# A decoder layer on eight cores: tile 3's stacked keys and queries are sent ahead of the rows of b1, b2 and the inner norm

## The chip, the cores and the metric

One Trainium2 chip, 8 of its cores. Every core runs the same program on its own eighth of the batch and none talks to another. A core has five engines: TensorE (PE: matmuls, with PEld its weight loads), VectorE (DVE), ScalarE (ACT), GpSimd (POOL) and SyncE (SP), which here only issues transfers. The metric is the device time in microseconds of the slowest core.

## The reference

64 sequences of 64 tokens with 256 features go through a layer with a norm after each part:

```
x = _layernorm(x + _L0_attn_ref(x, Wq, Wkv, Wo, bo))
x = _layernorm(x + _L0_xattn_ref(x, ctx_2048, Wq, bq, Wk, bk, Wv, bv, Wo, bo))
x = _layernorm(x + _L0_ffn_ref(x, w1, b1, ln_g, ln_b, w2, b2))
```

The first attention masks every score alike (each allowed pair gets -1e9), so that it is a mean of the values. The second is over channels: sequence position and feature change roles, with 8 heads of 8 channels over 256 positions, rotary positions on queries and keys, softmax and an output projection:

```
scores = jnp.einsum('bhtc,bhsc->bhts', q, k) / math.sqrt(K_CH)
p_attn = jax.nn.softmax(scores, axis=-1)
out = jnp.einsum('bhts,bhsc->bhtc', p_attn, v)
```

The feed-forward part is built of two ternary linear maps with quantised inputs, 256 to 1024 and back:

```
def bitlinear158(x, w, b):
    xq = act_quant(rms_norm(x))
    wq = weight_quant(w)
    return jnp.einsum('bsd,od->bso', xq, wq) + b
h = jax.nn.silu(bitlinear158(x, w1, b1))
h = jax.nn.gelu(h, approximate=False)
h = layer_norm(h, ln_g, ln_b)
return bitlinear158(h, w2, b2)
```

## The kernel before

A core has 8 sequences, as 4 tiles of 128 partitions (two sequences each). For each tile t the second attention scores 16 pairs of head and sequence (PAIRS), four pairs at a time: a set, of which a tile has 4. The order of the work is written out by hand for each engine, and the engines meet at semaphores.

Keys and queries are split in float16 into a high and a low half (k_parts and q_parts, two rows of 256 per partition), by VectorE for tile 0's queries and by POOL for all else (split_k, split_q). A matmul of a set reads a stack of four slots: partitions s, s + 4, s + 8, ... of k_stack[t] hold slot s, which is the high or the low half as K_PART and Q_PART say. The stacks are filled by SP: stack_part sends one copy for each slot, 64 KB from on-chip memory to on-chip memory, so that a tile has 4 copies for k_stack and 4 for q_stack. Each waits in SP's program for its half (k_high, k_low, q_high, q_low). TensorE starts a tile (attention, L713 in score_set) after a wait on k_stacked[t] and q_stacked[t].

A tile on TensorE is: for each of its sets, the 8 score matmuls (L713), something that fills the gap (fill: an output projection of the tile before, or a turn of tokens), and the weighing of the set before (weigh, L730), which needs the exponentials that ScalarE makes of the scores (L500, two for each set). In tile 3 that filling work is turn_tokens(0) (L777) and tile 2's turn_o, turn_back and project_out. After tile 3 comes up(0) (L793 and L795): the first map of the feed-forward part for tile 0. It adds b1 by a matmul with b1_rows, 9 rows on 9 partitions, and so waits for b1_spread.

Four other inputs are sent by SP in the same queue. b1 is loaded early and split by POOL into three bfloat16 parts (split_b1); 9 copies (L310) turn these parts into the rows b1_rows. b2 (L311), ln_g (L312) and ln_b (L313) are loaded from device memory and spread over all partitions: 128 KB, 512 KB and 512 KB. Their readers are POOL's add_b2(0) (L410), VectorE's centre_hidden(0) (L1197) and hidden_norm(0) (L1205). On POOL, power2(1) (L403), which VectorE's second_norm(1) (L1162) waits for, stands behind add_b2(0).

SP's order: the loads that the start needs and w1; then for each tile the 4 key copies and the 4 query copies; w2 and b1 between keys and queries of tile 1; the b1 rows, b2, ln_g and ln_b after tile 2; then tile 3's copies; then the outputs.

Of the kernel before, what the change touches and what calls it, by code (L numbers as in the profile page):

```python
# [28 lines left out]
P = 128  # L29
# [18 lines left out]
PARTS = 3  # L48
# [10 lines left out]
def build(nc, x, ctx_in, attn_w, qk_w, rope, vo_w, bo_attn, w1t, w2t, b1, ln_g, ln_b, b2, out):  # L59
    with ExitStack() as stack:  # L60
        def sb(name, shape, dt=F32):
            return stack.enter_context(nc.sbuf_tensor(name, shape, dt))

        def sem(name):
            return stack.enter_context(nc.semaphore(name))
# [4 lines left out]
        def per_tile(name, shape, dt=F32):  # L70
# [23 lines left out]
        b1_parts = sb("b1_parts", [P, PARTS, KCH], BF16)  # L94
        b1_left = sb("b1_left", [P, PARTS - 1, KCH])
        b1_rows = sb("b1_rows", [PARTS * PARTS, INNER], BF16)
# [3 lines left out]
        ln_g_s, ln_b_s = sb("ln_g_s", [P, INNER]), sb("ln_b_s", [P, INNER])  # L100
        b2_s = sb("b2_s", [P, DIM])
# [75 lines left out]
        b1_loaded, ln_g_loaded, ln_b_loaded, b2_loaded = (  # L177
            sem(n) for n in ("b1_loaded", "ln_g_loaded", "ln_b_loaded", "b2_loaded"))
# [7 lines left out]
        b1_split, b1_spread, u_split, eye_b16_made = (sem(n) for n in ("b1_split", "b1_spread", "u_split", "eye_b16_made"))  # L186
# [84 lines left out]
        @block.sync  # L271
        def _(sp):
            rest = slice(1, TILES)
            sp.dma_start(x_s[:, 0, :], x[:, 0, :]).then_inc(x_loaded[0], 16)
            def load_attn_w(i):
                sp.dma_start(attn_w_s[:, i, :, :].rearrange("p m n -> p (m n)"),
                             attn_w[:, 2 * DIM * i:2 * DIM * i + 2 * DIM]).then_inc(attn_w_loaded[i], 16)

            load_attn_w(0)
            sp.dma_start(ctx_s[:, 0, :], ctx_in[:, 0, :]).then_inc(ctx_loaded[0], 16)  # L280
            sp.dma_start(qk_w_s[:, :], qk_w).then_inc(qk_w_loaded, 16)
            load_attn_w(1)
            sp.dma_start(bo_row[:, :], bo_attn.partition_broadcast(1)).then_inc(bo_attn_loaded, 16)
            sp.dma_start(rope_s[:, :, :], rope).then_inc(rope_loaded, 16)
            sp.dma_start(vo_w_s[:, :], vo_w).then_inc(vo_w_loaded, 16)
            sp.dma_start(ctx_s[:, rest, :], ctx_in[:, rest, :]).then_inc(ctx_loaded[1], 16)
            sp.dma_start(x_s[:, rest, :], x[:, rest, :]).then_inc(x_loaded[1], 16)
            sp.dma_start(w_raw[:, 0, :], w1t).then_inc(w_loaded[0], 16)

            def stack_part(parts, part, made, t, slots, stack, stacked):  # L290

                sp.wait_ge(made, t + 1)
                for s in range(SLOTS):
                    if slots[s] == part:
                        sp.dma_start(stack[s::SLOTS, :, :], parts[t][:, part, :]).then_inc(stacked[t], 16)

            for t in range(TILES):
                stack_part(k_parts, 0, k_high, t, K_PART, k_stack[t], k_stacked)
                stack_part(k_parts, 1, k_low, t, K_PART, k_stack[t], k_stacked)
                if t == 1:  # L300

                    sp.dma_start(w_raw[:, 1, :], w2t).then_inc(w_loaded[1], 16)
                    sp.dma_start(b1_s[:, :], b1).then_inc(b1_loaded, 16)
                stack_part(q_parts, 0, q_high, t, Q_PART, q_stack[t], q_stacked)
                stack_part(q_parts, 1, q_low, t, Q_PART, q_stack[t], q_stacked)
                if t == 2:
                    for row in range(PARTS * PARTS):
                        if row == 0:
                            sp.wait_ge(b1_split, 2 * PARTS - 1)
                        sp.dma_start(b1_rows[row:row + 1, :], b1_parts[:, row % PARTS, :]).then_inc(b1_spread, 16)  # L310
                    sp.dma_start(b2_s[:, :], b2.partition_broadcast(P)).then_inc(b2_loaded, 16)  # L311
                    sp.dma_start(ln_g_s[:, :], ln_g.partition_broadcast(P)).then_inc(ln_g_loaded, 16)  # L312
                    sp.dma_start(ln_b_s[:, :], ln_b.partition_broadcast(P)).then_inc(ln_b_loaded, 16)  # L313
            for t in range(TILES):
                sp.wait_ge(out_made, t + 1)
                sp.dma_start(out[:, t, :], finished[t][:, :]).then_inc(stored[t], 16)
            for t in range(TILES):
                sp.wait_ge(stored[t], 16)
# [1121 lines left out]
```

## Time and profile before

| | |
|---|---|
| median of 3 runs (lowest to highest) | 117.97 us (117.96 to 119.62) |
| the profiled execution | 118.43 us |
| span of its slowest core, core 0 | 116.7 us |
| spans of the other cores | 108.5 to 115.7 us |
| busy on core 0: PE, DVE, ACT, POOL | 72%, 62%, 62%, 46% of the span |
| longest waits of PE on core 0 | 5.4 us for ACT's `shared`, 4.5 us for the transfer into `q_stack` |

The busy shares are means over stages that differ much. A wait in the trace is the idle time of an engine just before an instruction, with what ended it in brackets. The span is the time from the first to the last instruction of a core; the execution's time has 1.73 us more than core 0's span.

### The profile page before, as it was taken

To read this page: it belongs to the slowest core of one execution; us is meant where nothing else is said; L and a number is where in the kernel's file an instruction comes from. 1 tells how busy PE (TensorE), PEld (TensorE's weight loads), DVE (VectorE), ACT (ScalarE), POOL (GpSimd) and SP (SyncE) were. 2 spreads that over 40 slices of the span, in tenths; PEclk is the share of its full clock that TensorE was granted. 3 is DMA by queue.
4 is the path that set the end of the run, shared out by engine and by line. 5 is a ranking of instruction groups with operands and counts; after the bars stand their busy time and mean duration, and the time that the engine had idled before them with its cause. 6 is when DMAs were issued, how large, how long until landed. Compare 5 with 4: busy or idle time off the path is not lost. (4 is left out here: it accounts for less than half of the span.)

```text
span 116.7 us, 2118 instructions; the slowest of 8 cores (108.5 to 116.7 us)
## 1 busy us (share of the span) xinstructions
PE 84.5 (72%) x704; PEld 53.5 (46%) x704; DVE 72.1 (62%) x216; ACT 72.9 (62%) x110; POOL 53.3 (46%) x110
## 2 busy tenths in 40 slices
PE   4959999986699789797059999987739320588800
PEld 4956898862244454443024533543525210476500
DVE  1010759779959612497205695287959786999880
ACT  5001127859489989979037389649991999769200
POOL 8602269634685395028200074017687238840340
PEclk9996799999679999999855589999996785559975
DMA  3999933239332121048900000000000000000022
GB/s 67 157 202 276 324 146 98 60 93 303 108 99 65 46 28 11 17 149 122 277 20 6 0 0 0 6 0 3 0 0 0 0 0 0 0 0 0 6 89 97
DMA packets 8654, 8.39 MB, mean 72 GB/s; under 512 B 2241, under 2 KB 7362, under 8 KB 8386
## 3 DMA queue, kind: packets, MB, share of 16 engines
q1 hardware_dynamic: 8642, 8.23, 26.7%
q8 instruction: 7, 0.11, 0.4%
q14 instruction: 5, 0.04, 0.2%
HBM read 5.59 MB, written 0.52 MB: 52 GB/s over the span
## 5 line engine op out<-in xcount | busy, mean ns | idle before, releaser
L500 ACT ACTIVATE probs<-score 128x1024 f32<-128x1024 f32 x32 | 31.3, 1039 | 10.4 <-PE score L713 10.3
L730 PE MATMUL pv<-probs,v_cols 128*32 128x256 f32 x256 | 19.7, 431 | 2.3 <-ACT probs L500 1.6
L630 PE MATMUL score<-ones_mean 128*128 128x128 f32 x54 | 11.8, 381 | 1.5 <-DVE mean_block L1268 1.5
L630 PEld LDWEIGHTS score<-ones_mean 128*128 128x128 f32 x54 | 10.9, 288 | 2.6 <-DVE mean_block L1268 1.5
L730 PEld LDWEIGHTS pv<-probs,v_cols 128*32 128x32 f32 x256 | 7.4, 118 | 10.2 <-issue 4.0
L713 PE MATMUL score<-q_stack,k_stack 32*128 32x256 f16 x128 | 7.4, 305 | 5.0 <-DMA q_stack<-q_parts 4.5
L399 POOL TENSOR_TENSOR rstd<-var,minus_half 128x1 f32<-128x1 f32 x8 | 4.6, 572 | 10.3 <-DVE var L1015 10.3
L359 POOL TENSOR_SCALAR u_parts<-u_col 128x3 bf16<-128x3 f32 x4 | 1.1, 285 | 17.8 <-DVE u_col L1179 17.8
L822 PE MATMUL misc<-ternary,shared 128*128 128x256 f16 x16 | 2.9, 345 | 5.4 <-ACT shared L550 5.4
L713 PEld LDWEIGHTS score<-q_stack,k_stack 32*128 32x128 f16 x128 | 2.2, 95 | 9.5 <-DMA k_stack<-k_parts 4.9
L403 POOL TENSOR_TENSOR rstd<-var,minus_half 128x2 f32<-128x2 f32 x4 | 2.8, 704 | 7.5 <-DVE var L1156 7.5
L524 ACT ACTIVATE w_raw<-score,scale 128x1024 f32<-128x1024 f32 x4 | 4.5, 1118 | 2.6 <-PE score L795 2.6
L333 POOL TENSOR_TENSOR x_s<-x_s,bo_attn_s 128x256 f32<-128x256 f32 x4 | 3.0, 782 | 5.7 <-ACT bo_attn_s L567 4.9
L743 PE MATMUL misc<-vo_w_s,o_raw 128*128 128x72 f32 x32 | 5.3, 317 | 0.5 <-DVE y L1148 0.3
L1205 DVE SCALAR_TENSOR_TENSOR w_raw<-hz,rstdh,ln_b_s 128x1024 f32<-128x1024 f32 x4 | 5.1, 1277 | 0.7 <-POOL rstdh L399 0.7
L743 PEld LDWEIGHTS misc<-vo_w_s,o_raw 128*128 128x128 f32 x32 | 4.7, 225 | 1.7 <-ACT o_raw L506 0.8
L1197 DVE SCALAR_TENSOR_TENSOR hz<-w_raw,mean_h,ln_g_s 128x1024 f32<-128x1024 f32 x4 | 5.0, 1282 | 0.6 <-POOL mean_h L381 0.6
L795 PE MATMUL score<-ternary,xq_t 128*128 128x512 f16 x16 | 5.3, 414 | 0.0
L480 ACT COPY v_cols<-score 128x128 f32<-128x128 f32 x8 | 1.8, 280 | 5.6 <-PE score L679 5.6
L1188 DVE TENSOR_SCALAR xq_t<-misc 128x256 f16<-128x256 f16 x2 | 0.6, 292 | 7.4 <-PE misc L778 7.4
L416 POOL TENSOR_SCALAR w_raw<-w_raw,w_inv 128x1024 f32<-128x1024 f32 x4 | 4.4, 1125 | 1.4 <-DVE w_step L1123 1.4
L1208 DVE TENSOR_REDUCE toph<-w_raw 128x1 f32<-128x1024 f32 x4 | 4.9, 1220 | 0.1
(170 smaller groups left out, 211.3 us busy)
## 6 DMA issues: line engine op xcount, KB each, us to landing
w_raw<-w1t SPq DMA_DIRECT2D x1, 1024.0 KB, 10.9
k_stack<-k_parts SPq DMA_DIRECT2D x16, 64.0 KB, 1.9
q_stack<-q_parts SPq DMA_DIRECT2D x16, 64.0 KB, 2.1
w_raw<-w2t SPq DMA_DIRECT2D x1, 1024.0 KB, 5.9
attn_w_s<-attn_w SPq DMA_DIRECT2D x2, 256.0 KB, 5.1
ln_g_s<-ln_g SPq DMA_DIRECT2D x1, 512.0 KB, 7.5
ln_b_s<-ln_b SPq DMA_DIRECT2D x1, 512.0 KB, 8.9
out<-x SPq DMA_DIRECT2D x4, 128.0 KB, 2.5
```

The source lines that it names most:

```text
L399: nc.gpsimd.tensor_tensor(rstd[:, t:t + 1], var[:, t:t + 1], minus_half[:, :], ALU.pow).then_inc(done, 1)
L416: nc.gpsimd.tensor_scalar(raw, raw, w_inv[:, i:i + 1], ROUND32, ALU.mult, ALU.add).then_inc(w_round, 1)
L500: nc.scalar.activation(probs[n % RING][:, :, :], score[n % SCORE_PAIRS][:, :, :], ACT.Exp, scale=SCALE).then_inc(exped, 1)
L524: nc.scalar.activation(hidden[t], pair[:, :, :].rearrange("p a n -> p (a n)"), ACT.Silu, scale=scale1[:, t:t + 1]).then_inc(silu_made, 1)
L630: nc.tensor.matmul(bank[:, 0:P], ones_mean[:, :], ones_mean[:, :], start=True, stop=True)
L713: last = nc.tensor.matmul(bank, k_stack[t][rows, j, keys], q_stack[t][rows, j, :], start=True, stop=True)
L730: last = nc.tensor.matmul(pv[ROWS * i:ROWS * i + ROWS, j // 2, :], v_cols[t][:, half, QUAD * j + i, :], weights, start=(half == 0 and j % ...
L743: last = nc.tensor.matmul(misc[:, at:at + PAIRS // 2 * V_COLS], o_raw[b][:, P * half:P * half + P], used_rows, start=True, stop=True)
L795: last = nc.tensor.matmul(pair[:, half, :], xq_t[t][:, m, :], w1q[:, m, columns], start=False, stop=(m == 1))
L1197: nc.vector.scalar_tensor_tensor(hz[t % 2][:, :], hidden[t], mean_h[:, t:t + 1], ln_g_s[:, :], ALU.subtract, ALU.mult).then_inc(hz_made, 1)
L1205: nc.vector.scalar_tensor_tensor(hy[t], hz[t % 2][:, :], rstdh[:, t:t + 1], ln_b_s[:, :], ALU.mult, ALU.add).then_inc(hy_made, 1)
L1208: nc.vector.tensor_reduce(toph[:, t:t + 1], hy[t], AX.X, ALU.max, apply_absolute_value=True).then_inc(toph_made, 1)
```

## The change

The block that sends the nine b1 copies, b2, ln_g and ln_b moves from inside the loop over the tiles (after tile 2) to behind the loop (after tile 3). Nothing else differs; lines below it move up by one.

```diff
@@ -303,14 +303,13 @@
                 stack_part(q_parts, 0, q_high, t, Q_PART, q_stack[t], q_stacked)
                 stack_part(q_parts, 1, q_low, t, Q_PART, q_stack[t], q_stacked)
-                if t == 2:
-                    for row in range(PARTS * PARTS):
-                        if row == 0:
-                            sp.wait_ge(b1_split, 2 * PARTS - 1)
-                        sp.dma_start(b1_rows[row:row + 1, :], b1_parts[:, row % PARTS, :]).then_inc(b1_spread, 16)
-                    sp.dma_start(b2_s[:, :], b2.partition_broadcast(P)).then_inc(b2_loaded, 16)
-                    sp.dma_start(ln_g_s[:, :], ln_g.partition_broadcast(P)).then_inc(ln_g_loaded, 16)
-                    sp.dma_start(ln_b_s[:, :], ln_b.partition_broadcast(P)).then_inc(ln_b_loaded, 16)
+            for row in range(PARTS * PARTS):
+                if row == 0:
+                    sp.wait_ge(b1_split, 2 * PARTS - 1)
+                sp.dma_start(b1_rows[row:row + 1, :], b1_parts[:, row % PARTS, :]).then_inc(b1_spread, 16)
+            sp.dma_start(b2_s[:, :], b2.partition_broadcast(P)).then_inc(b2_loaded, 16)
+            sp.dma_start(ln_g_s[:, :], ln_g.partition_broadcast(P)).then_inc(ln_g_loaded, 16)
+            sp.dma_start(ln_b_s[:, :], ln_b.partition_broadcast(P)).then_inc(ln_b_loaded, 16)
```

SP's queue around tile 3, as the difference of the two programs; the k_stack and q_stack rows are tile 3's eight copies (`b_rows` are the b1 rows, `b_s` is b2).

```order
-L310 DMA b_rows<-b_parts 1x128x8 x9
-L311 DMA b_s<-b 128x256
-L312 DMA ln_g_s<-ln_g 128x1024
-L313 DMA ln_b_s<-ln_b 128x1024
 L295 DMA k_stack<-k_parts 32x4x256 x4
 L295 DMA q_stack<-q_parts 32x4x256 x4
-L316 DMA out<-x 128x256 x4
+L309 DMA b_rows<-b_parts 1x128x8 x9
+L310 DMA b_s<-b 128x256
+L311 DMA ln_g_s<-ln_g 128x1024
+L312 DMA ln_b_s<-ln_b 128x1024
```

The twelve other transfers now stand behind tile 3's eight, ahead of the outputs.

On POOL, in the program after the change: the steps of tile 0's tokens after its second norm and what follows them. The row with `b2_loaded` is add_b2(0), and the next one is power2(1).

```order
L358 TENSOR_SCALAR u_parts<-u_col 128x3 [waits u_made]
L362 TENSOR_TENSOR u_left<-u_col,u_parts 128x1 [waits u_split]
L358 TENSOR_SCALAR u_parts<-u_left 128x3 [waits u_split]
L362 TENSOR_TENSOR u_left<-u_left,u_parts 128x1 [waits u_split]
L358 TENSOR_SCALAR u_parts<-u_left 128x3 [waits u_split]
L409 TENSOR_TENSOR tokens<-tokens,b_s 128x256 [waits b2_loaded,xq_made]
L402 TENSOR_TENSOR rstd<-var,minus_half 128x2 [waits ms2_made]
```

No row moved on POOL; what its wait on `b2_loaded` stands for is now issued later in SP's queue.

## Rows read from the trace of the kernel before

**Rows 1.** The cores: span, mean granted TensorE clock

```profile
core 0: 116.7 us, clock 0.849
core 1: 112.3 us, clock 0.872
...
core 3: 113.0 us, clock 0.874
core 4: 115.7 us, clock 0.862
...
core 6: 108.5 us, clock 0.888
core 7: 112.6 us, clock 0.911
```

**Rows 2.** TensorE's timeline, core 0: start, us, instructions [idle before, releaser]

```profile
59.52 0.62 PE L713 MATMUL score<-q_stack,k_stack 32*128 32x256 f16 x8 [4.47 <-DMA q_stack<-q_parts]
```

**Rows 3.** The same at tile 3's first scores, cores 4 and 3

```profile
56.80 0.62 PE L713 MATMUL score<-q_stack,k_stack 32*128 32x256 f16 x8 [5.07 <-DMA q_stack<-q_parts]
...
57.64 0.41 PE L713 MATMUL score<-q_stack,k_stack 32*128 32x256 f16 x8 [1.38 <-DMA q_stack<-q_parts]
```

**Rows 4.** Waits of TensorE, core 7: us in total, times, longest

```profile
PE score L713 <- DMA q_stack<-q_parts: 1.5, 1, 1.5
```

**Rows 5.** Windows, cores 0, 6, 4, 3, 5: us, PE PEld DVE ACT POOL busy, PEclk, DMA

```profile
59.52:71.17 11.65, 11.47 (x112) 5.25 (x112) 7.17 (x21) 7.79 (x11) 2.78 (x6) 0.64 0.01 1
...
54.24:63.02 8.78, 7.96 (x111) 3.92 (x112) 7.40 (x25) 8.29 (x12) 3.25 (x8) 1.00 0.01 2
...
56.80:68.91 12.11, 12.10 (x111) 5.35 (x112) 6.96 (x20) 8.19 (x11) 2.77 (x6) 0.59 0.01 1
...
57.64:66.09 8.45, 7.89 (x111) 3.92 (x111) 6.25 (x19) 7.78 (x11) 2.88 (x7) 1.00 0.01 2
...
56.11:65.80 9.69, 9.35 (x112) 4.15 (x112) 6.26 (x19) 7.80 (x11) 2.17 (x6) 0.82 0.01 2
```

**Rows 6.** SP's timeline, core 0, from the b1 copies on

```profile
40.25 6.88 SPq L310 DMA_DIRECT2D b_rows<-b_parts  x9
47.17 1.25 SPq L311 DMA_DIRECT2D b_s<-b  x1
...
49.41 3.99 SPq L295 DMA_DIRECT2D k_stack<-k_parts  x4
53.45 2.61 SPq L295 DMA_DIRECT2D q_stack<-q_parts  x4
```

**Rows 7.** POOL's timeline, core 0

```profile
38.83 0.67 POOL L350 TENSOR_TENSOR q_parts<-q,q_parts 128x256 f16<-128x256 f32 x1
...
54.70 0.72 POOL L410 TENSOR_TENSOR tokens<-tokens,b_s 128x256 f32<-128x256 f32 x1
56.46 0.71 POOL L403 TENSOR_TENSOR rstd<-var,minus_half 128x2 f32<-128x2 f32 x1 [1.04 <-DVE var L1156]
```

**Rows 8.** Transfers, core 0: k_stack's, q_stack's, then w1's and b2's issue (KB, us to landing)

```profile
DMA to landing us min/median/max: 1.9/1.9/7.7
...
DMA to landing us min/median/max: 1.9/2.1/4.7
...
w_raw<-w1t SPq DMA_DIRECT2D x1, 1024.0 KB, 10.9
...
b_s<-b SPq DMA_DIRECT2D x1, 128.0 KB, 4.9
```

**Rows 9.** Transfers of core 0, 53 to 56 us, then 56 to 58.4 us

```profile
DMA packets 122, 0.44 MB, mean 147 GB/s; under 512 B 14, under 2 KB 14, under 8 KB 122
...
DMA packets 1108, 0.67 MB, mean 279 GB/s; under 512 B 129, under 2 KB 1061, under 8 KB 1108
```

**Rows 10.** VectorE's timeline, core 0: the first reader of ln_g

```profile
83.15 2.48 DVE L1197 SCALAR_TENSOR_TENSOR hz<-w_raw,mean_h,ln_g_s 128x1024 f32<-128x1024 f32 x2
```

**Rows 11.** VectorE's timeline, core 6: tile 1's second norm

```profile
58.80 0.40 DVE L1162 TENSOR_SCALAR tokens<-y,mv,rstd 128x256 f32<-128x256 f32 x1
```

## The prediction

> **What bounds the kernel now.** The spans of the cores come first: the metric is the slowest core, core 0 with 116.7 us, then core 4 with 115.7, while core 6 needs 108.5 for the same program [rows 1]. So the question is what cores 0 and 4 have that core 6 lacks. The waits of TensorE answer it: on core 0 the first score matmul of tile 3 starts at 59.52 after 4.47 us of idleness ended by a transfer into q_stack [rows 2]; on core 4 the same wait is 5.07 us and on core 3 1.38 us [rows 3], on core 7 1.5 us [rows 4], and core 6 doesn't have it.
>
> The windows show a second loss behind the wait. I call "tile 3" the stretch from its first score matmul to the first matmul of up(0). It takes 11.65 us on core 0, with a mean granted clock of 0.64 of full speed: much of it is at the lower level of 1.2 GHz [rows 5]. On core 6 it takes 8.78 us at 1.00, the level of 2.4 GHz. TensorE had been idle before it on core 0 and not on core 6. Core 4 repeats it: 12.11 us at 0.59. Core 3 idled shortly and kept 1.00 [rows 5].
>
> Why the transfer is late is seen in SP's queue. The nine copies of b1's parts take SP from 40.25 to 47.13, b2 the next 1.25 us, and with the two loads of ln_g and ln_b tile 3's key copies are issued only at 49.41 and its query copies from 53.45 to 56.06 [rows 6]. They were ready long before: POOL ends q's low half of tile 3 at 39.50 [rows 7]. Once issued they are slow too. A key copy usually lands 1.9 us after its issue, at worst 7.7; a query copy 2.1, at worst 4.7 [rows 8]. Packets say what is ahead: from 53 to 56 us 122 packets carried 0.44 MB, 3.6 KB each, which are the loads; from 56 to 58.4 us 1108 packets carried 0.67 MB, 605 bytes each, and these are mostly the stack copies, whose rows have 512 bytes [rows 9]. The copies wait behind 1 MB of inner norm rows whose first reader on VectorE starts at 83.15 [rows 10].
>
> **The change, part by part.** No instruction is added or removed. Eight stack copies of tile 3 move ahead of nine b1 copies, b2, ln_g and ln_b in one queue.
>
> *Tile 3's stacks.* They are issued 49.41 - 40.25 = 9.16 us earlier. The key copies start at 40.25. Four copies took 3.99 us here with the queue full and the query copies 2.61 [rows 6]; I take 2.6 for each four, as nothing large is ahead of them now, so the last is issued by 45.4. With 2.1 us to landing they are in SBUF at 47.5. From both sides: 1.9 us gives 47.3; the full-queue 3.99 us for each four and the worst 7.7 us give 40.25 + 8 + 7.7 = 55.9. TensorE wants them at 59.52 - 4.47 = 55.05 on core 0. At the usual values there are 7 us in hand, at the worst 0.9 us are missing. I take no wait.
>
> *The stall and its clock.* On core 0 the wait of 4.47 us goes, and tile 3 takes core 6's 8.78 us and not 11.65, a further 2.87: together 7.34, so 109.4 us. On core 4 it is 5.07 + (12.11 - 8.78) = 8.40: 115.7 becomes 107.3. What limits tile 3 then is ScalarE with its eight exponentials: it is busy for 8.29 of core 6's 8.78 us [rows 5], so it can't get much shorter.
>
> *But another core is slowest then.* Core 3 loses only its 1.38 us of wait. Its tile 3 took 8.45 us [rows 5] because exponentials had drained during the wait; unstalled I give it 8.78, 0.33 more. 113.0 - 1.38 + 0.33 = 111.95. Core 7: 112.6 - 1.5 + 0.33 = 111.4. Core 1 had 112.3 before [rows 1], which bounds it. The new span is therefore about 112.0, 4.7 us less and not 7.3.
>
> *The rows of b1, later.* All that is now behind the stacks moves by the 5.2 us of eight copies. The last b1 copy is issued at about 52.3 and, with the 4.9 us of the b2 load behind it as an upper bound, has landed by 57.2. The reader is up(0), at 55.05 + 8.78 = 63.8 on core 0. 6.6 us in hand: cost nothing; tile 3's scores hide it.
>
> *b2, later.* Issued at 52.4, landed 4.9 us later [rows 8]: 57.3. Its reader is not harmless: POOL's addition for tile 0, now at 54.70 [rows 7], starts at 57.3 and ends at 58.0, and behind it on POOL stands the power for tile 1's second norm (0.71 us, now at 56.46 [rows 7]), which VectorE needs. That norm starts on core 6 at 58.80 [rows 11], which is 4.56 us after tile 3's start at 54.24 [rows 5], as it stands behind VectorE's scaling of tile 2's output. On core 0 that is 59.6; the power is ready at 58.7. 0.9 us in hand: cost nothing, but this is the thinnest cover of the change. Below, 0; above, with w1's landing time of 10.9 us [rows 8], the longest of any load, b2 lands at 63.3, which is 6.0 later and 5.1 past the cover.
>
> *ln_g and ln_b, later.* With 10.9 us to landing they are there by 65; VectorE reads them from 83.15 now [rows 10], and from 75.8 where core 0's 7.34 us are gone. Nothing. Their traffic meets no other transfer of weight any more.
>
> *Sum.* The profiled execution took 118.43 us with a span of 116.7, so 1.73 lie outside. 112.0 + 1.73 = 113.7. That execution lies 0.46 above the median of 117.97, and against the median I forecast 117.97 - 4.7 = **113.3 us**.
>
> **The rivals.**
> *Clock (chance 0.05).* With the gaps closed, all eight cores work on scores at the same time, so the chip could hold the clock below full speed in tile 3. Core 5's tile 3 had a mean clock of 0.82 and took 9.69 us [rows 5], 0.91 over 8.78; on core 3 that gives 114.2. Against it: cores 3 and 6 ran tile 3 at 1.00 while others ran theirs. The Trainium skill ("TensorE: Matmul & The Clock Gate", Part 1) says that a die whose cores, from the third on, run dense matmuls at once is held to a reduced clock. By that rule this rival would be the likely one; the trace doesn't bear it out where tile 3 ran unstalled.
>
> *A clock drop stays on the slowest core (0.08).* Another pause could still drop the clock there; price 2.87 us on core 3: 116.2. Core 6, which has no wait, shows none in this stretch.
>
> *Everything follows core 0 (0.06).* If core 3's lateness was chance, the slowest core may be near 109.4: 117.97 - 7.3 = 110.7.
>
> *The change doesn't do what it says (0.04).* The copies could be late for their own sake. Then the time stays at 118.0. It needs over 55.05 - 45.4 = 9.6 us to landing; the longest was 7.7, behind 1 MB.
>
> *Slower (0.03).* b2 late. POOL sits in the addition, the power for tile 1 is late, then VectorE's norm, the two ternary weight steps and tile 2's sum behind it, then TensorE. Beyond the 0.9 us of cover each microsecond could cost one. It takes back core 3's 4.7 us only if b2 lands after 57.3 + 0.9 + 4.7 = 62.9. A landing of 10.9 us, at 63.3, gives 118.4; to be slower by over 2% it must land after 65.3, 13 us after its issue.
>
> **How the numbers follow.** The forecast has 0.74: 113.3, and 112.2 to 114.6 for itself, since the tails of the cores after tile 3 differ by about a microsecond. The range takes in the clock rival's 114.2 and reaches from 111.6 to 115.6; out of it lie the full gain of core 0, most of the second rival, and the last two: somewhat under 2 in 10. About 2% is what a measurement of this kernel can tell from no change; that puts the border at 115.6. Faster: forecast, clock, core 0's full gain and a little of the second rival, 0.87. Within 2%: rest of the second, the change without effect, a mild b2 delay, 0.10. Slower: 0.03.
>
> **What would show each step.** SP's timeline: tile 3's copies issued from about 40.3 to 45.5 and landing in about 2 us. TensorE: no wait on a stack in tile 3 on any core, tile 3 in about 8.8 us at a clock of 1.00 on the slowest core. POOL: the b2 addition about 2.6 us later, and VectorE's norm of tile 1 not waiting for a power. Spans: cores 0 and 4 lose 7 to 8 us, core 6 nothing, and a core that hardly stalled is the slowest. The forecast is wrong if up(0) waits for b1's rows, if tile 3 stays at a mean clock under 0.9, or if the cores after the change start tile 3 later than before without having waited.

## The result, and the profile after

| | before | after |
|---|---|---|
| median | 117.97 us (117.91 to 119.62, 4 runs) | 113.73 us (113.09 to 114.84, 4 runs) |
| profiled execution | 118.43 us | 113.19 us |
| span of the slowest core | 116.7 us (core 0) | 111.4 us (core 3) |
| spans of all cores | 108.5 to 116.7 us | 108.2 to 111.4 us |

The ratio is 0.963, with a 95% interval from 0.955 to 0.971: faster. The ratio comes from the fast executions alone, those in which neither group of four cores (a die) ran longer at a lower clock, while the medians are over all. The forecast was 113.3 us. On the chips of three later sessions the kernel before took 117.59, 119.94 and 120.25 us, and on the last two of them the kernel after took 113.44 and 113.84, so the gain differs with the session while the time after hardly does.

The cores after the change, as in [rows 1]:

```profile
core 0: 111.2 us, clock 0.888
core 1: 110.4 us, clock 0.875
...
core 3: 111.4 us, clock 0.860
core 4: 108.8 us, clock 0.870
...
core 6: 109.1 us, clock 0.887
core 7: 110.4 us, clock 0.906
```

The spans of cores 0 and 4 shrank by 5.5 and 6.9 us, that of core 3 by 1.6, that of core 6 not at all. The spread over the cores shrank from 8.2 to 3.2 us. SP's queue on core 0, which answers to [rows 6]:

```profile
40.27 2.54 SPq L295 DMA_DIRECT2D k_stack<-k_parts  x4
42.85 2.54 SPq L295 DMA_DIRECT2D q_stack<-q_parts  x4
45.43 6.83 SPq L309 DMA_DIRECT2D b_rows<-b_parts  x9
52.31 0.59 SPq L310 DMA_DIRECT2D b_s<-b  x1
```

Tile 3's copies go out from 40.27 to 45.39, as forecast. TensorE's timeline on core 0 then has no wait for a stack, against 4.47 us in [rows 2]:

```profile
54.81 1.07 PE L729 MATMUL pv<-probs,v_cols 128*32 128x256 f32 x16 [0.32 <-ACT o_raw L505]
55.81 0.41 PE L712 MATMUL score<-q_stack,k_stack 32*128 32x256 f16 x8
56.56 1.07 PE L729 MATMUL pv<-probs,v_cols 128*32 128x256 f32 x16 [0.34 <-ACT probs L499]
```

And the windows of tile 3, core 0 and then core 3 (us, busy times of PE, PEld, DVE, ACT, POOL, granted clock, DMA share, GB/s), where [rows 5] had 11.65 us at 0.64 on core 0:

```profile
55.81:64.68 8.87, 7.97 (x116) 3.92 (x112) 7.63 (x25) 8.38 (x12) 3.84 (x7) 1.00 0.32 130
...
57.02:65.89 8.87, 7.97 (x115) 3.92 (x112) 7.49 (x25) 8.38 (x12) 4.21 (x8) 1.00 0.34 127
```

All eight cores take 8.86 or 8.87 us for tile 3 at a clock of 1.00, the level of 2.4 GHz. On cores 0 and 3 ScalarE is busy for 8.38 us of it, so little is left to gain in this stretch.

b2 is the place where the margin was thin. POOL on core 0, as in [rows 7]:

```profile
58.71 0.99 POOL L409 TENSOR_TENSOR tokens<-tokens,b_s 128x256 f32<-128x256 f32 x1 [3.15 <-DMA b_s<-b]
59.67 0.89 POOL L402 TENSOR_TENSOR rstd<-var,minus_half 128x2 f32<-128x2 f32 x1
```

The norm that needs this power starts 4.82 us after tile 3's start, where [rows 11] had 4.56 us on core 6:

```profile
60.63 0.41 DVE L1161 TENSOR_SCALAR tokens<-y,mv,rstd 128x256 f32<-128x256 f32 x1
```

POOL waits 3.15 us for b2 and its power ends at 60.56, 0.07 us before VectorE starts: the forecast 0.9 us of cover was nearly gone. Tile 3's 8.87 us show no cost of it here.

### The profile page after: what moved, and what is told of

Its sections match the earlier page's. It is cut to its first block and busy times, and to the rows that moved or that the text cites. A ratio compares the mean times of both kernels' runs of the same rounds, so it can differ in the third digit from the quotient of the medians.

```text
span 111.4 us, 2118 instructions; the slowest of 8 cores (108.2 to 111.4 us)
## 1 busy us (share of the span) xinstructions
PE 81.2 (73%) x704; PEld 52.6 (47%) x704; DVE 72.0 (65%) x216; ACT 72.8 (65%) x110; POOL 53.6 (48%) x110
## 5 line engine op out<-in xcount | busy, mean ns | idle before, releaser
L729 PE MATMUL pv<-probs,v_cols 128*32 128x256 f32 x256 | 18.0, 400 | 2.8 <-ACT probs L499 1.9
L712 PE MATMUL score<-q_stack,k_stack 32*128 32x256 f16 x128 | 6.8, 280 | 0.6 <-issue 0.6
L402 POOL TENSOR_TENSOR rstd<-var,minus_half 128x2 f32<-128x2 f32 x4 | 3.5, 867 | 6.2 <-DVE var L1155 6.2
L685 PE MATMUL misc<-tokens,qk_w_s 128*128 128x256 f32 x16 | 4.9, 435 | 0.0
L742 PE MATMUL misc<-vo_w_s,o_raw 128*128 128x72 f32 x32 | 4.4, 280 | 0.7 <-DVE y L1147 0.3
L541 ACT ACTIVATE abs_dump<-w_raw 128x1024 f32<-128x1024 f32 x4 | 4.2, 1053 | 0.9 <-DVE w_raw L1204 0.8
```

Of the source, the lines that this page charges most:

```text
L685: last = nc.tensor.matmul(misc[:, DIM * i:DIM * i + DIM], w, tokens[t][:, :], start=True, stop=True)
L712: last = nc.tensor.matmul(bank, k_stack[t][rows, j, keys], q_stack[t][rows, j, :], start=True, stop=True)
L729: last = nc.tensor.matmul(pv[ROWS * i:ROWS * i + ROWS, j // 2, :], v_cols[t][:, half, QUAD * j + i, :], weights, start=(half == 0 and j % ...
```

## The experiments

The theory: tile 3's copies are late because they share the path with 1 MB of inner norm rows and are issued after nine b1 copies; the pause that follows also lowers TensorE's clock for tile 3. Rivals: the time of issue alone is to blame, or the bytes alone; the low clock has another cause; and, later, the queue's order against the shared engines.

### ln_g and ln_b alone behind the stacks

```diff
+            sp.dma_start(ln_g_s[:, :], ln_g.partition_broadcast(P)).then_inc(ln_g_loaded, 16)
+            sp.dma_start(ln_b_s[:, :], ln_b.partition_broadcast(P)).then_inc(ln_b_loaded, 16)
             for t in range(TILES):
                 sp.wait_ge(out_made, t + 1)
```

(The same two lines are taken from behind b2.)

> The kernel before with ln_g and ln_b alone sent behind tile 3's stacks; the nine b1 copies and b2 stay ahead. My theory (the copies wait in SP's queue behind 1 MB of inner norm rows, and their own issue is late too): the first key copy is issued at about 48.5 on a core like core 0 instead of 49.4, the last query copy is out by 53.6 and lands 2.1 us later, at 55.7, against the 55.05 at which TensorE wants it. A wait of 0 to 0.7 us is left, no clock drop, 113.7 to 114.5 us. Rival (the 9 us that SP spends on issuing are what makes them late, the bytes ahead don't matter): only 1 us of 9.2 is won, waits of 3 to 4 us stay on the slow cores, 116 to 117.5 us.

113.57 us (113.38 to 115.07), against 117.59 (115.11 to 120.53) before on this chip. No core waits for a stack, and the clock of tile 3 is 1.00 everywhere. The copies were still issued late, the last ones at 48.7 to 53.2 us: a late issue alone doesn't make TensorE wait, it takes the megabyte ahead as well. The same kernel again, beside the whole change on another chip:

> The kernel before with ln_g and ln_b alone sent behind tile 3's stacks, again, beside the whole change on one chip. If the rest of the change (b1 copies and b2 behind too) adds nothing, the two are within 0.5 us; if the thin margin of the stacks matters in the timed runs, this one is 0.5 to 1 us slower than the whole change.

115.02 us (113.38 to 117.21) beside 113.84 (112.34 to 114.92). The medians are 1.2 apart, but the ranges overlap, so the times alone settle nothing. The trace shows what is thin. On core 2 (SP's copies, then TensorE's first scores of tile 3):

```profile
51.95 2.54 SPq L295 DMA_DIRECT2D q_stack<-q_parts  x4
```

```profile
55.91 0.41 PE L713 MATMUL score<-q_stack,k_stack 32*128 32x256 f16 x8 [1.03 <-DMA q_stack<-q_parts]
```

The last copy is out at 54.49 behind the b1 copies, and two cores wait 1.03 us. With the whole change it was out at 45.39 on core 0, 9 us earlier.

### The b1 copies alone behind the stacks

```diff
+            for row in range(PARTS * PARTS):
+                if row == 0:
+                    sp.wait_ge(b1_split, 2 * PARTS - 1)
+                sp.dma_start(b1_rows[row:row + 1, :], b1_parts[:, row % PARTS, :]).then_inc(b1_spread, 16)
             for t in range(TILES):
                 sp.wait_ge(out_made, t + 1)
```

(The same four lines are taken from ahead of b2.)

> The kernel before with the nine b1 copies alone sent behind tile 3's stacks; b2, ln_g and ln_b stay ahead. My theory: the stacks are still behind 1.1 MB, but all of it is issued 6.9 us earlier, so the last query copy lands by about 53.5 even with the slow 4.7 us to landing: no wait of TensorE, 113.2 to 114.2 us. Rival (the bytes ahead alone decide): TensorE still waits 2 us or more on several cores and the time stays above 116 us.

114.67 us (113.36 to 116.21): the median is 0.5 above my range and below the rival's 116. The traced execution is the longest, 116.21, and its slowest core, core 4, began tile 3 at 57.40 without a wait, so what made it slow isn't the stacks. In the trace no core waits for a stack and tile 3 runs at 1.00. SP's queue on core 0, then how long all of its key copies took to land (us: least, median, most):

```profile
41.39 0.43 SPq L308 DMA_DIRECT2D ln_g_s<-ln_g  x1
41.86 0.43 SPq L309 DMA_DIRECT2D ln_b_s<-ln_b  x1
42.34 4.81 SPq L295 DMA_DIRECT2D k_stack<-k_parts  x4
47.19 2.58 SPq L295 DMA_DIRECT2D q_stack<-q_parts  x4
```

```profile
DMA to landing us min/median/max: 1.8/2.1/8.2
```

A key copy still took 8.2 us to land (7.7 in [rows 8]), so behind the loads the copies are as slow as before. They just start early enough. In these first traces either part of the change removes the wait alone, so the gains don't add up.

### Half a megabyte more ahead

The load of ln_g is sent twice, once into a tile that nobody reads (the lines that make the tile and its semaphore are left out here):

```diff
+                    sp.dma_start(spare_s[:, :], ln_g.partition_broadcast(P)).then_inc(spare_loaded, 16)
                     sp.dma_start(ln_g_s[:, :], ln_g.partition_broadcast(P)).then_inc(ln_g_loaded, 16)
```

> The kernel before with one more load of ln_g (512 KB, into a tile that nobody reads) ahead of tile 3's stacks: the suspected cost made half as large again. My theory: 0.5 MB at the 147 to 170 GB/s of the loads adds 3.0 to 3.5 us to the landing of the stacks on every core, and as the waits grow past 3 us on most cores the clock falls on them too. Core 3, 113.0 before, would get 113.0 + 3.3 + 3.3 = 119.6, core 0 116.7 + 3.3 = 120.0: 121 to 122.5 us. Rival (the copies are late for their own sake or by SP's time of issue): under 0.7 us more, 118 to 118.8 us.

122.9 us (120.6 to 125.91), 5.3 above the kernel before (115.11 to 120.53) and 0.4 above my range. All eight cores wait for a stack, 2.3 to 7.5 us, and all eight lose clock in tile 3. Core 1:

```profile
61.15 0.62 PE L717 MATMUL score<-q_stack,k_stack 32*128 32x256 f16 x8 [4.77 <-DMA q_stack<-q_parts]
```

```profile
61.15:72.79 11.64, 11.31 (x112) 5.17 (x112) 7.23 (x22) 7.79 (x11) 2.78 (x6) 0.66 0.01 1
```

In the trace of the kernel before it had waited 2.1 us and kept its clock; now it waits 4.77 and its tile 3 takes 11.64 us. That is the cost made larger in both of its parts. My working by core was off, though: core 3, put at 119.6, waited 2.34 us and took 113.4.

### The loads from another queue

```diff
+            nc.gpsimd.dma_start(ln_g_s[:, :], ln_g.partition_broadcast(P)).then_inc(ln_g_loaded, 16)
+            nc.gpsimd.dma_start(ln_b_s[:, :], ln_b.partition_broadcast(P)).then_inc(ln_b_loaded, 16)
             for i in range(2):
                 for part in range(2):
                     round_weights(i, part)
```

(Here and in the next run the two lines are taken out of SP's queue.)

> The kernel before with ln_g and ln_b issued by GpSimd ahead of its weight rounding (at about 41 us), and nothing else moved: the stacks are still behind the b1 copies and b2 in SP's queue, and the 1 MB moves in about the same stretch or up to 7 us earlier, but from another queue. Theory: what holds the stacks is their place in one queue; off that queue they land in 2 to 3 us and the wait of TensorE is under 1 us, 113.7 to 114.8 us. Rival (the transfers share the engines' bandwidth, whichever queue): if the 1 MB is still moving at 50 to 56 us, the copies take 5 us or more and the time stays at 117 to 118 us. When the loads move tells which of the two the run speaks for.

113.71 us (112.16 to 115.09), one wait for a stack, 0.54 us on core 0. But it tells nothing of the queue: POOL issued the loads at 40.0 and 40.7, and this is core 0 from 42 to 48 us, and then from 48 to 56 (packets, MB, share of the engines):

```profile
q0 software_dynamic: 265, 0.95, 59.4%
q1 hardware_dynamic: 1183, 0.05, 22.3%
```

```profile
q1 hardware_dynamic: 1265, 0.62, 64.2%
```

The megabyte had moved by 48 us, before most of the stack copies came (SP issued them from 46.33 to 54.73). So the loads were put behind the weight rounding:

```diff
             for i in range(2):
                 for part in range(2):
                     round_weights(i, part)
+            nc.gpsimd.dma_start(ln_g_s[:, :], ln_g.partition_broadcast(P)).then_inc(ln_g_loaded, 16)
+            nc.gpsimd.dma_start(ln_b_s[:, :], ln_b.partition_broadcast(P)).then_inc(ln_b_loaded, 16)
```

> The kernel before with ln_g and ln_b issued by GpSimd behind its weight rounding, at about 45.5 us, so that their 1 MB moves at 47 to 53 us while SP's eight copies of tile 3 (issued 46.5 to 54) move too, from another queue. Theory of one queue's order: the copies no longer stand behind the loads and each lands in 2 to 3 us, so that TensorE waits under 0.7 us, 113.5 to 114.8 us. Rival (shared bandwidth): copies and loads slow each other down, the last copies still land in 5 to 7 us, waits of 2 to 4 us stay on some cores, and the time is 116 to 118 us.

117.49 us (115.25 to 119.06), against 112.34 to 114.92 for the kernel after the change on the same chip and 112.16 to 115.09 for the same loads 6 us earlier on another. Seven cores wait, 0.2 to 2.3 us, and two of them, cores 0 and 5, take 11.2 us for tile 3. Core 0's first scores, and its queues from 50 to 56 us:

```profile
58.32 0.41 PE L713 MATMUL score<-q_stack,k_stack 32*128 32x256 f16 x8 [2.30 <-DMA q_stack<-q_parts]
```

```profile
q0 software_dynamic: 248, 0.90, 56.3%
q1 hardware_dynamic: 372, 0.18, 36.3%
```

My expectation of under 0.7 us falls: with the loads in GpSimd's queue, SP's queue is held up too. But its 0.18 MB must not be read as stack copies. 172 of its 372 packets are under 512 B, and b2, which still stands ahead of the stacks there, makes up 0.13 MB. On core 0 b2 took 8.2 us to land and a key copy behind it up to 9.1. With the loads behind the stacks, on the same chip, it was 3.8 us and at most 2.8. Over all cores the slowest key copy took 4.8 to 9.1 us here and 2.7 to 4.0 there.

How much of this is the copies' place behind a slow b2, and how much is sharing of their own, this run doesn't separate. Nor do the core's own loads explain all of it: in the run with the earlier loads b2 took 7.2 us on core 0, though the loads were through by 48 us. The Trainium skill ("DMA: Bandwidth & Descriptors", Queues, rings and completion order) says that a DMA engine takes turns between queues packet by packet. The trace agrees in that both queues move in the same stretch; whose packet followed whose, these counts don't show.

### The pause and the clock

Two kernels are built on top of the change, so that the stacks are never late. In the first, TensorE waits for ln_g ahead of tile 3:

```diff
                 pe.wait_ge(q_stacked[t], 16 * SLOTS)
+                if t == TILES - 1:
+                    pe.wait_ge(ln_g_loaded, 16)
```

> The kernel after the change, with TensorE waiting for ln_g's landing (about 61 us) before tile 3: a pause of about 4 to 5.5 us is put back on every core, with no transfer of the stacks late. My theory (an idle TensorE also loses its full clock for most of tile 3, 2.9 us on top of the wait): tile 3 takes 11.5 to 12.2 us at a mean clock of 0.6 to 0.7 on the cores with the long pause, and the time is 113.7 + 4.5 + 2.9 = 120 to 122 us. Rival (the low clock of cores 0 and 4 came with the transfers' traffic or by chance, not by the pause): tile 3 keeps 8.5 to 8.8 us at 1.00, 118 to 119 us.

In the second it does warming matmuls ahead of that wait:

```diff
+                if t == TILES - 1:
+                    pe.wait_ge(exped, 22)
+                    warm_up(16, score[0][:, 0, :])
+                    pe.wait_ge(ln_g_loaded, 16)
```

> The same wait before tile 3, but TensorE works through it: 16 warming matmuls (4.1 us at the 0.256 us that one took before) into a score bank that is overwritten afterwards, then the wait for ln_g. My theory: the clock stays at 1.00 and tile 3 takes 8.5 to 8.8 us; the pause itself stays, 113.7 + 4.5 = 117.5 to 119 us, about 3 us under the unfilled one. Rival (the pause isn't what drops the clock): both take the same time.

121.58 us (119.29 to 122.37) and 120.86 us (117.83 to 123.47). The medians are 0.7 apart with wide ranges, and the traced executions 1.75 (119.58 and 117.83), so my 3 us can't be read from the times, and the second median lies above my range of 117.5 to 119. The traces are clear. With the bare pause, core 0 (timeline, then the window of tile 3):

```profile
60.56 0.62 PE L712 MATMUL score<-q_stack,k_stack 32*128 32x256 f16 x8 [4.59 <-DMA ln_g_s<-ln_g]
```

```profile
60.56:72.20 11.64, 11.55 (x111) 5.25 (x111) 7.07 (x21) 7.78 (x11) 2.77 (x6) 0.63 0.04 14
```

With the pause filled, core 6 (the 16 warming matmuls stand as 32 in the trace):

```profile
55.48 3.83 PE L629 MATMUL score<-ones_mean 128*128 128x128 f32 x32
60.11 0.40 PE L712 MATMUL score<-q_stack,k_stack 32*128 32x256 f16 x8 [0.80 <-DMA ln_g_s<-ln_g]
```

```profile
60.11:68.56 8.45, 7.90 (x112) 3.92 (x112) 6.25 (x19) 7.79 (x11) 2.17 (x6) 1.00 0.08 33
```

Seven cores of the first paused 1.95 to 5.2 us and took 10.8 to 12.1 us for tile 3 at 0.59 to 0.68. All eight of the second took 8.44 or 8.45 us at 1.00, though they started tile 3 as late. No stack was late in either, so it is the idle TensorE that loses the clock, and it costs 2.4 to 3.7 us on top of the wait.

### b2 ahead of the b1 copies

```diff
+            sp.dma_start(b2_s[:, :], b2.partition_broadcast(P)).then_inc(b2_loaded, 16)
             for row in range(PARTS * PARTS):
```

(The line is taken from behind the loop.)

> The kernel after the change with b2 sent ahead of the nine b1 copies (still behind tile 3's stacks). GpSimd's wait for b2 (3.15 us on core 0, 1.3 to 2.4 on others) goes, as b2 lands about 6 us earlier, at 52. My theory: that wait was covered, the time stays within 0.3 us of the kernel after the change, 113.3 to 114.2 us. Rival (the cover was used up, and GpSimd's late power for tile 1's norm costs time on the slowest core): 0.3 to 0.6 us faster, near 113.2 us.

114.25 us (113.01 to 115.13). POOL's wait for b2 is gone on all cores. The median is 0.8 above that of the kernel after the change, where I had allowed 0.3. Beside it on the same chip the kernel after the change, as it is:

> The kernel after the change as it is, beside the others on the same chip. 113.1 to 114.3 us, as it was measured first; no core waits for a stack in tile 3.

113.44 us (113.01 to 116.84). The ranges overlap and show no difference. But in this traced execution VectorE's norm of tile 1 did wait for the power on four cores, 0.34 to 1.30 us. In a third trace of the same kernel it waited 1.57 us on core 0 and 2.02 on core 6:

> The kernel after the change as it is, as the measure for the other runs on this chip: 113.1 to 114.3 us.

113.84 us (112.34 to 114.92). Core 6 there, POOL first:

```profile
61.20 0.74 POOL L409 TENSOR_TENSOR tokens<-tokens,b_s 128x256 f32<-128x256 f32 x1 [5.54 <-DMA b_s<-b]
```

```profile
62.64 0.41 DVE L1161 TENSOR_SCALAR tokens<-y,mv,rstd 128x256 f32<-128x256 f32 x1 [2.02 <-POOL rstd L402]
```

Its tile 3 still took 8.87 us, and its rest after tile 3 45.94 us, within the 45.5 to 47.5 of all cores. If the late norm cost anything, it is less than this spread lets one see.

### What makes a core the slowest now

Core 3, the slowest in the trace after the change, began tile 3 at 57.02 us, the other seven at 52.43 to 55.94. It was late at the start already. TensorE's timeline:

```profile
9.90 1.22 PE L932 MATMUL score<-bo_row,ones_row 1*128 1x256 f32 x2 [3.19 <-DMA bo_row<-bo_attn]
```

On the kernel after the change, the 1 KB row of the first attention's bias is sent second:

```diff
             sp.dma_start(x_s[:, 0, :], x[:, 0, :]).then_inc(x_loaded[0], 16)
+            sp.dma_start(bo_row[:, :], bo_attn.partition_broadcast(1)).then_inc(bo_attn_loaded, 16)
```

> The kernel after the change with the 1 KB row of the first attention's bias sent second and not sixth at the start. In the kernel after the change the first bias addition of GpSimd starts between 8.6 us (core 5, span 108.2) and 11.7 us (core 3, span 111.4): what is slowest now looks like a core whose first loads came late, and TensorE waits 0.2 to 3.2 us for this row. Theory: with the row early the wait goes on all cores, the slowest start moves forward by 1 to 2 us, and the time is 112.0 to 113.0 us. Rival (the row is one of several loads that are late together; the next one, the weights of the attention or the context, takes its place): within 0.4 us of the kernel after the change, 113.2 to 114.2.

113.46 us (113.06 to 113.58), against 113.84 (112.34 to 114.92) on the same chip: the rival. No core waits for the row, but six wait for the weights of the first attention (attn_w), core 1 the longest:

```profile
10.30 2.08 PE L662 MATMUL misc<-attn_w_s,vmean 128*128 128x256 f32 x4 [2.03 <-DMA attn_w_s<-attn_w]
```

It doesn't beat the change by anything that can be measured.

## Why the prediction was right, and where its steps were off

**What bounds it.** Right on cores 0 and 4: the wait ended by q_stack, and a low clock behind it. The late landing was read as copies that wait behind the loads in one queue. That is too narrow: with the loads in POOL's queue seven cores waited. The megabyte holds them up when it moves at the same time, from either queue; how it does so is left open.

**Stacks.** 40.3 to 45.4 was forecast, 40.27 to 45.39 measured, and no core waits.

**The stall and its clock.** The wait is gone and tile 3 takes 8.87 instead of the 8.78 us taken from core 6. The pair with the pause, empty and filled, shows that an idle TensorE before tile 3 causes a loss of this size. But core 0's span fell by 5.5 us, not by 7.34, and core 4's by 6.9, not 8.40. Core 0 began tile 3 at 55.81 and not at 55.05, and what follows tile 3 took 46.52 us, not 45.53. The starts of tile 3 and the rests after it differ by a microsecond and more between executions, which I had only for the range.

**Another core is slowest.** Right, and it was what brought the sum near: core 3 with 111.4 us, forecast 111.95. That the two are so close is partly luck: core 3 began tile 3 at 57.02 and not at 56.26, tile 3 took 0.09 us more than put down, and the rest 45.51 us where it had been 46.91. It was luck too that core 3 was the one: in the five executions on record of this first measurement the slowest cores were 3, 3, 7, 5 and 6. The forecast of 4.7 us less compares with 5.3 in the profiled spans and 4.24 in the medians.

**b1's rows.** No wait of up(0) in any trace after the change.

**b2.** The mis-sized term. Issue to landing was put at 4.9 us, and b2's landing at 57.3. On core 0 it took 6.3 us and POOL started at 58.71; on the other cores it took 4.5 to 5.8. On core 6 of the third trace it was issued only at 54.6, took 6.5 us, and POOL started at 61.20. The forecast sign "VectorE's norm of tile 1 not waiting for a power" therefore held in the first trace, with 0.07 us to spare, and failed in the other two, on four cores and on two. On core 0 POOL's two instructions also took 0.99 and 0.89 us for 0.72 and 0.71. My rule for the slower rival, that each microsecond beyond 0.9 could cost one, isn't what happened: 2.02 us late cost nothing that the trace shows.

**The rivals.** The clock rival fell in the traces: all eight cores ran tile 3 at 1.00 together. The full gain of core 0, the change without effect, and the slower case didn't come.

## What to carry to other kernels

Before ordering transfers, list for each the time of its first reader, and let what is read next go first; large loads for a later stage can hold up another queue's transfers too. Look at all cores: a gain on the slowest ends at the next slowest one. And count with a pause of TensorE the slower matmuls that may follow it, on core 0 here 2.87 us on top of 4.47.

## What was not expected

- Taking the loads out of SP's queue didn't free it while they moved: from 50 to 56 us SP's queue moved 0.18 MB, most of it b2, beside the 0.90 MB of the loads.
- Length alone didn't say which pause lowers the clock. In the kernel before, 2.10 us on core 1 left it at 1.00 and 2.44 on core 5 gave 0.82; with the bare pause 1.95 us on core 6 gave 0.68. With half a megabyte more ahead the longest pause of all, 7.47 us on core 5, left tile 3 at 0.83 and 9.69 us, and 3.36 us on core 2 gave 0.60 and 12.09 us. So 2.87 us is the price on one core, not a rule. Why is left open.
- Filling the pause kept the clock but showed no clear gain in the medians (120.86 beside 121.58 us, one of its runs at 123.47); the waits of those other executions aren't in a trace, so this stays open too.
